# Attention with a row-maximum pass: maxima by single PSUM banks, four score banks, matmuls of the two kinds issued in turn

## The chip, the core and the metric

The kernel runs on one core of a Trainium2 chip. The number that counts is the device time of one execution in microseconds (us). TensorE (PE) multiplies matrices, VectorE (DVE) and ScalarE (ACT) work on the results that PE leaves in its accumulator memory (PSUM, eight banks of 128 partitions x 512 fp32 numbers), GpSimd (POOL) does small work, and SyncE (SP) issues most transfers. The engines run their own instruction streams and wait for each other through semaphores. An instruction that waits holds up everything behind it on its engine.

## The reference

One transformer layer over 4096 tokens of width 256, with 16 heads of 16 numbers each, and then a gated feed-forward part:

```python
q = rope(x @ Wq.T + bq); k = rope(x @ Wk.T + bk); v = x @ Wv.T + bv
p = softmax(einsum('bhqd,bhkd->bhqk', q, k) / sqrt(256), axis=-1)
x = layernorm(x + einsum('bhqk,bhkd->bhqd', p, v) @ Wo.T)
h = silu((x @ w1.T) * s1) * ((x @ w2.T) * s2)
h = gelu((h @ h1.T) * t1); h = gelu((h @ h2.T) * t2)
x = layernorm(x + (h @ w3.T) * s3)
```

The softmax runs over all 4096 keys, in fp32, and its weights are large enough that the row maximum has to be known before the exponentials.

## The kernel before

**Stages.** In the trace, `project` fills the first 117 us: it makes q, k and v, applies the rotation, and leaves all keys (`k_all`) and values (`v_all`) in on-chip memory. `attend` follows up to about 2735 us, and `feed_forward` takes the rest. The change is inside `attend`.

**Units.** `attend` works through 32 units. A unit is one chunk of 512 queries (8 chunks, c) and one group of four heads (4 groups, g). Each unit needs two passes over the keys:

- *Maxima.* For each head and each tile of 128 queries, q times k is computed with queries on the partitions, 512 keys at a time, into a bank called `wide`, and DVE takes the maximum along the keys (`reduce_max`, line 902). A unit has 64 groups (MAXG) of two heads: a group holds two 512-key results (e = 0 and 1), which lie in the two banks of one `wide` tensor. There are two such tensors, `wide0` and `wide1`, so four banks. One DVE instruction reads both banks of one, 1024 numbers per partition. After the 64 groups one more small reduction (line 912) forms `top`.
- *Scores, exponentials, sums.* `top` is turned by PE into a bank of `scores` (`max_turn`, line 673), ACT negates it (`shift`, line 862), POOL splits it into three exact parts, and SP writes these as extra rows under q. Then q times k is computed again with keys on the partitions (`score_pair`, line 789), 51 rows at a time: 48 rows that hold the parts of q and three rows of shift. ACT takes the exponential of each 128 x 512 result (line 873) into a ring of eight `probs`, and PE multiplies them with the values into the bank `sums` (`sum_over`, line 687). There are three `scores` banks.

**Pairs.** Heads come in pairs: head e = 0 lies on partitions 0 to 63 and e = 1 on 64 to 127. The two matmuls of a pair use different halves of the PE's rows.

**Order on PE.** A unit has 32 steps kt of 128 keys. In a step, PE issues for each of its two halves: the two scores of a pair, the two matmuls of a maxima group, then the sums of the step before over half of the 512 queries (four heads, each shown as two instructions in the trace). The maxima run ahead: beside unit u's steps stand the groups of unit u+1, and from step 26 on (LEAD = 6) those of unit u+2. All maxima of unit 0 and the first 12 groups of unit 1 come alone, ahead of the first unit (117 to 204 us); I call it the opening. The last unit (`last_unit`) has no maxima beside it.

**What a PE instruction waits for.** The first score of a pair waits on `exps_done` until the exponentials have freed both banks. The first matmul of a maxima group waits on `wide_free`, which DVE raises when it has reduced the group two before. The first sums instruction of a step waits until the exponentials of the step before are done, and in step 1 also until ACT has stored the previous unit's sums (`mixed`, line 853). DVE waits on `wide_ready`, ACT on `scored`.

**Other work on DVE in this stage.** 88 pieces of the weights are scanned for low bits (`scan`, line 893, 128 x 256), about three per unit, at fixed places between the reductions.

Of the kernel before, what the change touches and what calls it, by code (L numbers as in the profile page):

```python
# [20 lines left out]
ALU = mybir.AluOpType  # L21
ACT = mybir.ActivationFunctionType
AX_X = mybir.AxisListType.X

P = 128
# [413 lines left out]
def attend(nc, io, q_parts, q_sb, q_in, heads_dram, shares_dram, w_dram, low_bits, block, kept, before, ident, mixed, first_chunk, last_stored, v_all, k_all):  # L439
# [6 lines left out]
    with ExitStack() as ctx:  # L446
# [8 lines left out]

        RING, BANKS = 8, 3
        QT = HG * TT
# [62 lines left out]
        w0_in, small0_in = fc.w_in, fc.small_in  # L520
        tok = [wide[1][:, b].rearrange("p (a d) -> p a d", a=2) for b in range(2)]
        flip = [wide[1][:, f] for f in range(FT)]

        last_banks = [scores[b][:] for b in range(BANKS)] + [wide[0][:, e] for e in range(PAIR)]

# [128 lines left out]
        def _(pe):  # L654
            def max_group(c, g, n):

                if n == 0:
                    max_start(c, g)
                u = c * NG + g
                j, t, b = n // (TT * NCH), n // NCH % TT, n % NCH  # L660

                pe.wait_ge(wide_free, u * MAXG + n + 1)
                for e in range(PAIR):
                    rows = slice(e * HALF, e * HALF + SHIFT_ROW)
                    last = pe.matmul(wide[n % 2][:, e], q_sb[g][rows, j, t * P:(t + 1) * P],  # L665
                                     k_all[rows, g * GP + j, b * CH:(b + 1) * CH], start=True, stop=True)
                last.then_inc(wide_ready, 1)

# [44 lines left out]
            def unread_pair(g):  # L713

                for e in range(PAIR):
                    rows = slice(e * HALF, e * HALF + SHIFT_ROW)
                    pe.matmul(wide[1][:, e], q_sb[g][rows, 0, 0:P], k_all[rows, g * GP, 0:CH], start=True, stop=True)

            def beside_last(g, kt):

                if kt == BITS_AT:

                    pe.wait_ge(low_bits_done, 1)
                    pe.wait_ge(ident_set, 3)
                    pe.matmul(wide[1][0:1, 0, 0:1], low_bits[:], ones[:], start=True, stop=True).then_inc(bits0_summed, 1)
                elif TOK_AT <= kt < TOK_AT + TT * FT:
                    tok_first(kt - TOK_AT)
                elif FLIP_AT <= kt < FLIP_AT + FT:
                    flip_first(kt - FLIP_AT)
                elif kt < BITS_AT:  # L730
                    unread_pair(g)
                elif ROOT_AT - 1 <= kt < FLIP_AT:

                    pe.wait_ge(norm0, TT)
                    unread_pair(g)
                elif kt >= SPLIT_BY:
                    pe.wait_ge(x1t0_step, 2 * FT)
                    unread_pair(g)

            def last_unit(g):  # L740

                u = UNITS - 1
                pe.wait_ge(shift_in, u * 96 + 192)
                pe.wait_ge(wide_free, 2 + UNITS * MAXG)
                for kt in range(KT):
# [32 lines left out]
            def unit(c, g, first=False, left=2):  # L778

                u = c * NG + g  # L780

                def score_pair(n):

                    s = slot(n, left > 0)
                    pe.wait_ge(exps_done, u * SLOTS + s + PAIR)
                    j = n % HG // PAIR
                    for e in range(PAIR):
                        rows = slice(e * HALF, e * HALF + SLOT)
                        pe.matmul(scores[(s + e) % BANKS][:], k_all[rows, g * GP + j, n // HG * P:(n // HG + 1) * P],  # L789
                                  q_sb[g][rows, j], start=True, stop=True).then_inc(scored, 1)  # L790

                def turn_at(n):
                    if n == TURN_AT and left > 0:

                        pe.wait_ge(exps_done, u * SLOTS + n + 1)
                        max_turn(u + 1, n % BANKS, scored)
# [45 lines left out]
        def _(act):  # L842
# [12 lines left out]
            def unit(c, g, first=False, last=False):  # L855
                u = c * NG + g
                for n in range(TILES):
                    if n == TURN_AT and not last:
                        act.wait_ge(scored, u * SLOTS + n + 1)

                        act.wait_ge(part_step, (u + 2) * ROUNDS)
                        act.activation(shift[:], scores[n % BANKS][0:QT, 0:P], ACT.Copy, scale=-1.0)\
                            .then_inc(exps_done, 1)
# [5 lines left out]
                    if n % HG == 0:  # L869

                        act.wait_ge(probs_free, u * KT + n // HG + 1)
                    bank = last_banks[n % len(last_banks)] if last else scores[s % BANKS][:]
                    act.activation(probs[n % RING][:], bank, ACT.Exp, scale=INV_SCALE)\  # L873
# [14 lines left out]
        def _(dve):  # L888
# [7 lines left out]
            def maxima(u):  # L896
# [8 lines left out]
                dve.wait_ge(wide_free, (u + 1) * MAXG + 2)  # L905

# [7 lines left out]
            for p in range(2):  # L914
                dve.sem_inc(mixed_free[p], 16 * HG)
            dve.sem_inc(wide_free, 2)
            dve.sem_inc(shift_in, 96)
# [14 lines left out]
            dve.wait_ge(bits0_summed, 1)  # L932
            dve.tensor_scalar(fc.flag[:, 0:1], wide[1][0:1, 0, 0:1], 1.0, None, ALU.min).then_inc(flag0_set, 1)
            dve.wait_ge(heads0_in, FT * 16)
# [523 lines left out]
```

## Time and profile before

| | us |
|---|---|
| median of 3 runs | 3412.61 (3412.25 to 3412.86) |
| the profiled execution | 3418.42 |
| its span in the trace | 3416.9 |

The profiled execution is 5.8 us above the median, and 1.5 us of it lie outside the span. Starts and lengths in the rows below are from the span's start. A row of the timeline that merges several instructions of one kind gives the first start and the length up to the last end. Busy time is not the same as work that could not be faster: a PE instruction's recorded length holds its weight load, its streaming and its way through the array, and consecutive instructions overlap. What tells the pace of an engine is the distance from start to start.

### The profile page before, as it was taken

The numbers are of one execution on the slowest core, as the hardware profiler recorded it, in microseconds if no ns is written. First come the engines' busy times: TensorE is split into PE (matmuls) and PEld (weight loads), VectorE is DVE, ScalarE is ACT, GpSimd is POOL, SyncE is SP. The second block draws the span as 40 slices with busy tenths as digits, with TensorE's granted clock in tenths as the row PEclk, the third lists the DMA queues.
The fourth block names the chain that finished last, engine by engine and source line by source line (L and its number), as shares of the span: only waits on it lengthen the run. The fifth ranks groups of instructions, "written<-read, shape, count | busy, mean of one in ns | idle before, by whom it ended". The sixth has DMA issues, their size and how long they took to land.

```text
span 3416.9 us, 66884 instructions
## 1 busy us (share of the span) xinstructions
PE 3351.6 (98%) x28070; PEld 1532.1 (45%) x28070; DVE 2985.4 (87%) x3116; ACT 2489.1 (73%) x4522; POOL 127.7 (4%) x288
## 2 busy tenths in 40 slices
PE   9689999999999999999999999999999999999998
PEld 5333333333333333333333333333333288888887
DVE  8999999999999999999999999999999145555554
ACT  5248888888888888888888888888888922222222
POOL 0000000000000000000000000000000000000000
PEclk9669999999999999999999999999999999999999
DMA  4200000000000010001000000000002020000000
GB/s 157 76 4 12 13 12 13 25 13 18 25 12 14 11 62 12 13 13 62 13 11 19 26 13 11 14 12 13 12 8 94 9 96 26 26 26 26 26 13 13
DMA packets 47618, 92.04 MB, mean 27 GB/s; under 512 B 9922, under 2 KB 21828, under 8 KB 47140
## 3 DMA queue, kind: packets, MB, share of 16 engines
q1 hardware_dynamic: 40628, 72.07, 6.7%
q0 software_dynamic: 6688, 15.68, 1.5%
q8 instruction: 222, 3.64, 0.4%
q14 instruction: 80, 0.66, 0.1%
HBM read 69.62 MB, written 28.84 MB: 29 GB/s over the span
## 4 chain that ended last, share of the span: by engine, by line
PE 91%; DVE 5%; ACT 2%; issue 1%; DMA 0%; SPq 0%; DVEq 0%
PE sums L687 32%; PE scores L789 25%; PE acc L1128 17%; PE wide L665 13%; DVE group_max L902 2%; PE tok L1175 2%; ACT probs L873 1%; PE tok L1101 1%; ACT mixed L853 1%; DVE pair L312 0%; DVE item L323 0%; DVE pair L320 0%; DVE item L319 0%; PE scores L755 0%; PE wide L755 0%
## 5 line engine op out<-in xcount | busy, mean ns | idle before, releaser
L902 DVE TENSOR_REDUCE group_max<-wide 128x2 f32<-128x1024 f32 x2048 | 2473.4, 1223 | 21.6 <-PE wide L665 14.7
L873 ACT ACTIVATE probs<-scores 128x512 f32<-128x512 f32 x4046 | 2198.7, 597 | 300.3 <-PE scores L789 48.9
L687 PE MATMUL sums<-probs,v_all 128*17 128x256 f32 (+1 forms) x16120 | 1281.1, 390 | 7.2 <-ACT mixed L853 6.3
L789 PE MATMUL scores<-q_sb,k_all 51*128 51x512 f32 x3968 | 990.4, 496 | 6.7 <-ACT probs L873 5.7
L665 PE MATMUL wide<-k_all,q_sb 48*128 48x512 f32 x4096 | 852.3, 412 | 29.2 <-DVE group_max L902 25.8
L789 PEld LDWEIGHTS scores<-q_sb,k_all 51*128 51x128 f32 x3968 | 371.2, 183 | 844.8 <-ACT probs L873 831.4
L687 PEld LDWEIGHTS sums<-probs,v_all 128*17 128x17 f32 x16120 | 267.3, 95 | 749.7 <-issue 370.8
L665 PEld LDWEIGHTS wide<-k_all,q_sb 48*128 48x128 f32 x4096 | 398.2, 191 | 68.1 <-DVE group_max L902 63.0
L1241 ACT ACTIVATE whole_hid<-acc,scale 128x512 f32<-128x512 f32 x128 | 84.6, 687 | 286.3 <-PE acc L1128 286.1
L1128 PE MATMUL acc<-hid_b,h2T 128*128 128x512 f32 x1024 | 234.9, 390 | 0.0
L1128 PE MATMUL acc<-hid_a,first_h1T 128*128 128x512 f32 x1024 | 233.4, 389 | 0.0
L1128 PEld LDWEIGHTS acc<-hid_a,first_h1T 128*128 128x128 f32 x1024 | 192.2, 188 | 39.9
L1128 PEld LDWEIGHTS acc<-hid_b,h2T 128*128 128x128 f32 x1024 | 192.3, 188 | 39.8
L1323 DVE CAST hid_a<-whole_hid 128x512 fp32r<-128x512 f32 x128 | 54.5, 426 | 154.8 <-ACT whole_hid L1241 152.6
L1232 ACT ACTIVATE gate<-acc,scale 128x512 f32<-128x512 f32 x64 | 44.0, 688 | 114.3 <-PE acc L1128 95.2
L1332 DVE SCALAR_TENSOR_TENSOR whole_hid<-acc,scale,gate 128x512 f32<-128x512 f32 x64 | 47.8, 746 | 65.3 <-PE acc L1128 40.6
L1323 DVE CAST hid_b<-whole_hid 128x512 fp32r<-128x512 f32 x64 | 27.2, 425 | 80.3 <-ACT whole_hid L1241 80.3
L1325 DVE TENSOR_TENSOR hid_a<-whole_hid,hid_a 128x512 fp32r<-128x512 f32 x128 | 88.7, 693 | 4.4
L1128 PE MATMUL acc<-x1t,first_w1T 128*128 128x512 f32 x256 | 68.7, 390 | 0.1
L1128 PE MATMUL acc<-x1t,first_w2T 128*128 128x512 f32 x256 | 68.4, 389 | 0.0
L1175 PE MATMUL tok<-w3T,hid_a 128*128 128x256 f32 x512 | 63.3, 284 | 0.0
L1175 PEld LDWEIGHTS tok<-w3T,hid_a 128*128 128x128 f32 x512 | 62.0, 192 | 0.1
(124 smaller groups left out, 1079.5 us busy)
## 6 DMA issues: line engine op xcount, KB each, us to landing
q_sb<-q_parts SPq DMA_DIRECT2D x192, 64.0 KB, 2.5
heads<-mixed SPq DMA_DIRECT2D x128, 34.0 KB
xt<-in_xT SPq DMA_DIRECT2D x8, 512.0 KB, 4.4
q_parts<-k_all SPq DMA_DIRECT2D x8, 512.0 KB, 3.3
q_parts<-parts SPq DMA_DIRECT2D x8, 512.0 KB, 3.3
w_words<-in_h1T POOLq DMA_DIRECT2D x32, 128.0 KB, 2.3
w_words<-in_h2T POOLq DMA_DIRECT2D x32, 128.0 KB, 2.3
heads_sb<-heads SPq DMA_DIRECT2D x16, 256.0 KB
```

Source lines behind the costliest of these rows:

```text
L665: last = pe.matmul(wide[n % 2][:, e], q_sb[g][rows, j, t * P:(t + 1) * P], k_all[rows, g * GP + j, b * CH:(b + 1) * CH], start=True, stop= ...
L687: last = pe.matmul(sums[32 * j:32 * j + HD + 1, cols], v_all[:, kt, g, j], probs[(kt * HG + j) % RING][:, cols], start=(kt == 0 and cols.s ...
L789: pe.matmul(scores[(s + e) % BANKS][:], k_all[rows, g * GP + j, n // HG * P:(n // HG + 1) * P], q_sb[g][rows, j], start=True, stop=True).t ...
L873: act.activation(probs[n % RING][:], bank, ACT.Exp, scale=INV_SCALE)\
L902: dve.reduce_max(group_max[:, n], wide[n % 2][:], AX_X).then_inc(wide_free, 1)
L1128: mm = pe.matmul(dst, w.bitcast(view), src[h].bitcast(view), start=(first and h == 0), stop=(last and h == 1))
L1175: mm = pe.matmul(tok[t // 2][:, t % 2], hid_a[h][:, i, t * P:(t + 1) * P].bitcast(view), w_sb["w3T"][:, i].bitcast(view), start=(i == 0 an ...
L1232: act.activation(gate[o % 2][:], acc[(2 * o) % 4][:], ACT.Silu, scale=scale[:, 0, o:o + 1])\
L1241: act.activation(whole[o % 4][:], acc[n % 4][:], ACT.Gelu, scale=scale[:, 2 + layer, o:o + 1])\
L1323: dve.tensor_copy(dst[0][:, k % HT], whole[k % 4][:]).then_inc(rounded, 1)
L1325: dve.tensor_tensor(dst[1][:, k % HT], whole[k % 4][:], dst[0][:, k % HT].bitcast(F32), ALU.subtract)\
L1332: dve.scalar_tensor_tensor(out=whole[o % 4][:], in0=acc[(2 * o + 1) % 4][:], scalar=scale[:, 1, o:o + 1], in1=gate[o % 2][:], op0=ALU.mult ...
```

## The change

The four banks of `wide` become three single banks, `wide0` to `wide2`, and the bank that comes free becomes a fourth `scores` bank. Each maxima matmul now is a tile of its own with its own wait and its own signal, and DVE reduces each tile by an instruction of its own (128 x 512 to 128 x 1). A tile may be written when the tile three before has been reduced. The two heads signal through two semaphores, `wide_ready[0]` and `wide_ready[1]`. Each score waits by itself until the exponential four before it has freed its bank. Since the slots of a unit (129) are no multiple of four, the bank is counted over all units. In a step the order on PE is now score, maximum, score, first half of the sums, score, maximum, score, maximum, second half of the sums, maximum. In the last unit `wide[0]` and the four score banks make up the five banks, and `wide1` and `wide2` take the place of the two banks of `wide[1]`.

```diff
-        RING, BANKS = 8, 3
+        RING, BANKS, WIDES = 8, 4, 3
-        scores = [psum(f"scores{b}", [P, CH]) for b in range(BANKS)]
-        wide = [psum(f"wide{b}", [P, 2, CH]) for b in range(2)]
+        scores = [psum(f"scores{b}", [P, CH]) for b in range(BANKS - 1)]
+        wide = [psum(f"wide{b}", [P, CH]) for b in range(WIDES)]
+        scores.append(psum(f"scores{BANKS - 1}", [P, CH]))
-        wide_ready = sem("wide_ready")
+        wide_ready = [sem(f"wide_ready{e}") for e in range(PAIR)]
...
-            def max_group(c, g, n):
-
-                if n == 0:
+            def max_tile(c, g, n, e):
+
+                if n == 0 and e == 0:
                     max_start(c, g)
                 u = c * NG + g
                 j, t, b = n // (TT * NCH), n // NCH % TT, n % NCH
 
-                pe.wait_ge(wide_free, u * MAXG + n + 1)
+                tile = (u * MAXG + n) * PAIR + e
+                pe.wait_ge(wide_free, tile + 1)
+                rows = slice(e * HALF, e * HALF + SHIFT_ROW)
+                pe.matmul(wide[tile % WIDES][:], q_sb[g][rows, j, t * P:(t + 1) * P],
+                          k_all[rows, g * GP + j, b * CH:(b + 1) * CH], start=True, stop=True).then_inc(wide_ready[e], 1)
+
+            def max_group(c, g, n):
                 for e in range(PAIR):
-                    rows = slice(e * HALF, e * HALF + SHIFT_ROW)
-                    last = pe.matmul(wide[n % 2][:, e], q_sb[g][rows, j, t * P:(t + 1) * P],
-                                     k_all[rows, g * GP + j, b * CH:(b + 1) * CH], start=True, stop=True)
-                last.then_inc(wide_ready, 1)
+                    max_tile(c, g, n, e)
...
-                def score_pair(n):
+                def score(n):
 
                     s = slot(n, left > 0)
-                    pe.wait_ge(exps_done, u * SLOTS + s + PAIR)
-                    j = n % HG // PAIR
-                    for e in range(PAIR):
-                        rows = slice(e * HALF, e * HALF + SLOT)
-                        pe.matmul(scores[(s + e) % BANKS][:], k_all[rows, g * GP + j, n // HG * P:(n // HG + 1) * P],
-                                  q_sb[g][rows, j], start=True, stop=True).then_inc(scored, 1)
+                    turn_at(n)
+                    pe.wait_ge(exps_done, u * SLOTS + s + 1)
+                    j, e = n % HG // PAIR, n % PAIR
+                    rows = slice(e * HALF, e * HALF + SLOT)
+                    pe.matmul(scores[(u * SLOTS + s) % BANKS][:], k_all[rows, g * GP + j, n // HG * P:(n // HG + 1) * P],
+                              q_sb[g][rows, j], start=True, stop=True).then_inc(scored, 1)
...
-                    score_pair(n)
-                    if groups:
-                        max_group(*groups[0])
+                    def maxima(m):
+                        if groups:
+                            max_tile(*groups[m // PAIR], m % PAIR)
+
+                    score(n)
+                    maxima(0)
+                    score(n + 1)
                     sums_of_previous(kt, slice(0, CH // 2))
-                    turn_at(n + PAIR)
-                    score_pair(n + PAIR)
-                    if groups:
-                        max_group(*groups[1])
+                    score(n + 2)
+                    maxima(1)
+                    score(n + 3)
+                    maxima(2)
                     sums_of_previous(kt, slice(CH // 2, CH))
+                    maxima(3)
...
                 for n in range(MAXG):
-                    dve.wait_ge(wide_ready, u * MAXG + n + 1)
-                    dve.reduce_max(group_max[:, n], wide[n % 2][:], AX_X).then_inc(wide_free, 1)
+                    for e in range(PAIR):
+                        dve.wait_ge(wide_ready[e], u * MAXG + n + 1)
+                        dve.reduce_max(group_max[:, n, e:e + 1], wide[((u * MAXG + n) * PAIR + e) % WIDES][:], AX_X)\
+                            .then_inc(wide_free, 1)
```

On PE, in the first unit, a step stood like this before (scores of two pairs, maxima of two groups, and the first half of a step's sums between them; the number behind `scores` and `wide` is the bank or the pair of banks):

```order
L789 MATMUL scores0<-q_sb0_69,k_all 128x512 [waits exps_done]
L789 MATMUL scores1<-q_sb0_69,k_all 128x512
L665 MATMUL wide1<-k_all,q_sb1_70 128x512 [waits wide_free]
L665 MATMUL wide1<-k_all,q_sb1_70 128x512
L687 MATMUL sums<-probs0,v_all 17x256
L687 MATMUL sums<-probs1,v_all 17x256
L687 MATMUL sums<-probs2,v_all 17x256
L687 MATMUL sums<-probs3,v_all 17x256
L789 MATMUL scores2<-q_sb0_69,k_all 128x512 [waits exps_done]
L789 MATMUL scores0<-q_sb0_69,k_all 128x512
```

The same place on PE in the changed kernel, from the second half of one step into the next (scores are line 793, maxima line 666, sums line 691 there):

```order
L793 MATMUL scores2<-q_sb0_69,k_all 128x512 [waits exps_done]
L666 MATMUL wide1<-k_all,q_sb1_70 128x512 [waits wide_free]
L793 MATMUL scores3<-q_sb0_69,k_all 128x512 [waits exps_done]
L666 MATMUL wide2<-k_all,q_sb1_70 128x512 [waits wide_free]
L691 MATMUL sums<-probs0,v_all 17x256
L691 MATMUL sums<-probs1,v_all 17x256
L691 MATMUL sums<-probs2,v_all 17x256
L691 MATMUL sums<-probs3,v_all 17x256
L666 MATMUL wide0<-k_all,q_sb1_70 128x512 [waits wide_free]
L793 MATMUL scores0<-q_sb0_69,k_all 128x512 [waits exps_done]
L666 MATMUL wide1<-k_all,q_sb1_70 128x512 [waits wide_free]
L793 MATMUL scores1<-q_sb0_69,k_all 128x512 [waits exps_done]
```

Between two blocks of sums there are still two scores and two maxima, but they alternate, and each of the four carries a wait of its own.

On DVE the reductions stood like this before:

```order
L902 TENSOR_REDUCE group_max<-wide1 128x2 [waits wide_ready]
L902 TENSOR_REDUCE group_max<-wide0 128x2 [waits wide_ready]
L902 TENSOR_REDUCE group_max<-wide1 128x2 [waits wide_ready]
L902 TENSOR_REDUCE group_max<-wide0 128x2 [waits wide_ready]
L902 TENSOR_REDUCE group_max<-wide1 128x2 [waits wide_ready]
```

In the changed kernel the reductions on DVE (now line 912) are:

```order
L912 TENSOR_REDUCE group_max<-wide1 128x1 [waits wide_ready0]
L912 TENSOR_REDUCE group_max<-wide2 128x1 [waits wide_ready1]
L912 TENSOR_REDUCE group_max<-wide0 128x1 [waits wide_ready0]
L912 TENSOR_REDUCE group_max<-wide1 128x1 [waits wide_ready1]
L912 TENSOR_REDUCE group_max<-wide2 128x1 [waits wide_ready0]
L912 TENSOR_REDUCE group_max<-wide0 128x1 [waits wide_ready1]
```

DVE goes round three banks instead of two pairs, with twice as many instructions of half the length.

## Rows read from the trace of the kernel before

**Rows 1.** Windows: busy us and instructions of PE, PEld, DVE, ACT, POOL; PEclk; DMA.

```profile
1000.00:1500.00 500.00, 497.58 (x4870) 175.16 (x4866) 496.64 (x429) 443.48 (x824) 20.51 (x47) 1.00 0.07 22
```

**Rows 2.** Waits, 500 to 2500 us: total us, times, longest us.

```profile
PEld scores L789 <- ACT probs L873: 674.8, 1596, 0.4
...
DVE group_max L902 <- PE wide L665: 7.0, 26, 0.3
```

**Rows 3.** Waits of the matmuls alone, 500 to 2500 us.

```profile
PE scores L789 <- ACT probs L873: 4.4, 26, 0.2
```

**Rows 4.** Timeline, 1500.3 to 1501.7 us (start us, length us, engine, line, operation).

```profile
1500.37 0.19 PEld L789 LDWEIGHTS scores<-q_sb,k_all 51*128 51x128 f32 x2 [0.42 <-ACT probs L873]
1500.38 0.49 PE L789 MATMUL scores<-q_sb,k_all 51*128 51x512 f32 x2
1500.48 0.19 PEld L665 LDWEIGHTS wide<-k_all,q_sb 48*128 48x128 f32 x2
1500.71 0.40 PE L665 MATMUL wide<-k_all,q_sb 48*128 48x512 f32 x2
1501.04 0.13 PEld L687 LDWEIGHTS sums<-probs,v_all 128*17 128x17 f32 x8 [0.36 <-ACT probs L873]
...
1501.59 0.19 PEld L789 LDWEIGHTS scores<-q_sb,k_all 51*128 51x128 f32 x2 [0.42 <-ACT probs L873]
```

**Rows 5.** Timeline of ACT at 1501 us: the exponential that frees the next scores' bank.

```profile
1500.90 0.60 ACT L873 ACTIVATE probs<-scores 128x512 f32<-128x512 f32 x1
```

**Rows 6.** Timeline, 1542.9 to 1544 us: exponentials, then the scores behind a turn.

```profile
1542.41 1.09 ACT L873 ACTIVATE probs<-scores 128x512 f32<-128x512 f32 x2
...
1543.55 0.51 PE L789 MATMUL scores<-q_sb,k_all 51*128 51x512 f32 x2 [0.17 <-ACT probs L873]
```

**Rows 7.** Timeline of DVE: one reduction of the steady stage, at 1501 us.

```profile
1501.15 1.23 DVE L902 TENSOR_REDUCE group_max<-wide 128x2 f32<-128x1024 f32 x1
```

**Rows 8.** Timeline: sums stored by ACT in two units, seven units apart.

```profile
1004.42 0.60 ACT L853 ACTIVATE mixed<-sums 128x512 f32<-128x512 f32 x1
...
1557.34 0.60 ACT L853 ACTIVATE mixed<-sums 128x512 f32<-128x512 f32 x1
```

**Rows 9.** Timeline of the opening: reductions of DVE, PE's next weight load.

```profile
124.28 3.48 DVE L902 TENSOR_REDUCE group_max<-wide 128x2 f32<-128x1024 f32 x3
...
126.68 0.29 PEld L665 LDWEIGHTS wide<-k_all,q_sb 48*128 48x128 f32 x2 [0.85 <-DVE group_max L902]
...
133.66 22.71 DVE L902 TENSOR_REDUCE group_max<-wide 128x2 f32<-128x1024 f32 x20
```

**Rows 10.** Groups of DVE instructions: count, busy us, mean ns, idle before.

```profile
L902 DVE TENSOR_REDUCE group_max<-wide 128x2 f32<-128x1024 f32 x2048 | 2473.4, 1223 | 21.6 <-PE wide L665 14.7
...
L893 DVE SCALAR_TENSOR_TENSOR bits<-w_words,bits 128x256 int32<-128x256 int32 x88 | 36.6, 415 | 0.0
...
L323 DVE TENSOR_TENSOR item<-item,pair 128x1024 f32<-128x1024 f32 x16 | 19.6, 1225 | 1.7
...
L937 DVE TENSOR_TENSOR heads_sb<-heads_sb,shares 128x512 f32<-128x512 f32 x2 | 1.3, 690 | 0.0
```

**Rows 11.** Timeline of DVE: two 512-column operations that do not wait for each other.

```profile
2668.78 1.29 DVE L937 TENSOR_TENSOR heads_sb<-heads_sb,shares 128x512 f32<-128x512 f32 x2
```

**Rows 12.** Timeline of DVE around a scan.

```profile
1555.39 1.23 DVE L902 TENSOR_REDUCE group_max<-wide 128x2 f32<-128x1024 f32 x1
1556.54 0.42 DVE L893 SCALAR_TENSOR_TENSOR bits<-w_words,bits 128x256 int32<-128x256 int32 x1
1556.87 2.35 DVE L902 TENSOR_REDUCE group_max<-wide 128x2 f32<-128x1024 f32 x2
```

**Rows 13.** Timeline of DVE at the end of a unit's maxima.

```profile
978.77 8.55 DVE L902 TENSOR_REDUCE group_max<-wide 128x2 f32<-128x1024 f32 x7
987.35 0.29 DVE L912 TENSOR_REDUCE top<-group_max 128x16 f32<-128x128 f32 x1
987.67 1.22 DVE L902 TENSOR_REDUCE group_max<-wide 128x2 f32<-128x1024 f32 x1
```

More of the change, by code:

```diff
@@ L520, in attend @@
         w0_in, small0_in = fc.w_in, fc.small_in
-        tok = [wide[1][:, b].rearrange("p (a d) -> p a d", a=2) for b in range(2)]
-        flip = [wide[1][:, f] for f in range(FT)]
-        last_banks = [scores[b][:] for b in range(BANKS)] + [wide[0][:, e] for e in range(PAIR)]
+        tok = [wide[1 + b][:].rearrange("p (a d) -> p a d", a=2) for b in range(2)]
+        flip = [wide[1 + f][:] for f in range(FT)]
+        last_banks = [scores[((UNITS - 1) * SLOTS + b) % BANKS][:] for b in range(BANKS)] + [wide[0][:]]
         def pieces_beside(u):
@@ L716, in unread_pair @@
                     rows = slice(e * HALF, e * HALF + SHIFT_ROW)
-                    pe.matmul(wide[1][:, e], q_sb[g][rows, 0, 0:P], k_all[rows, g * GP, 0:CH], start=True, stop=True)
+                    pe.matmul(wide[1 + e][:], q_sb[g][rows, 0, 0:P], k_all[rows, g * GP, 0:CH], start=True, stop=True)
             def beside_last(g, kt):
@@ L724, in beside_last @@
                     pe.wait_ge(ident_set, 3)
-                    pe.matmul(wide[1][0:1, 0, 0:1], low_bits[:], ones[:], start=True, stop=True).then_inc(bits0_summed, 1)
+                    pe.matmul(wide[1][0:1, 0:1], low_bits[:], ones[:], start=True, stop=True).then_inc(bits0_summed, 1)
                 elif TOK_AT <= kt < TOK_AT + TT * FT:
@@ L743, in last_unit @@
                 pe.wait_ge(shift_in, u * 96 + 192)
-                pe.wait_ge(wide_free, 2 + UNITS * MAXG)
+                pe.wait_ge(wide_free, WIDES + UNITS * MAXG * PAIR)
                 for kt in range(KT):
@@ L795, in turn_at @@
                         pe.wait_ge(exps_done, u * SLOTS + n + 1)
-                        max_turn(u + 1, n % BANKS, scored)
+                        max_turn(u + 1, (u * SLOTS + n) % BANKS, scored)
                 def sums_of_previous(kt, cols=slice(0, CH)):
@@ L861, in unit @@
                         act.wait_ge(part_step, (u + 2) * ROUNDS)
-                        act.activation(shift[:], scores[n % BANKS][0:QT, 0:P], ACT.Copy, scale=-1.0)\
+                        act.activation(shift[:], scores[(u * SLOTS + n) % BANKS][0:QT, 0:P], ACT.Copy, scale=-1.0)\
                             .then_inc(exps_done, 1)
@@ L871, in unit @@
                         act.wait_ge(probs_free, u * KT + n // HG + 1)
-                    bank = last_banks[n % len(last_banks)] if last else scores[s % BANKS][:]
+                    bank = last_banks[n % len(last_banks)] if last else scores[(u * SLOTS + s) % BANKS][:]
                     act.activation(probs[n % RING][:], bank, ACT.Exp, scale=INV_SCALE)\
@@ L900, in maxima @@
                 for n in range(MAXG):
-                    dve.wait_ge(wide_ready, u * MAXG + n + 1)
-                    dve.reduce_max(group_max[:, n], wide[n % 2][:], AX_X).then_inc(wide_free, 1)
+                    for e in range(PAIR):
+                        dve.wait_ge(wide_ready[e], u * MAXG + n + 1)
+                        dve.reduce_max(group_max[:, n, e:e + 1], wide[((u * MAXG + n) * PAIR + e) % WIDES][:], AX_X)\
+                            .then_inc(wide_free, 1)
                     if n % 20 == 12 and n // 20 < len(pieces_beside(u)):
                         scan(pieces_beside(u)[n // 20])
-                dve.wait_ge(wide_free, (u + 1) * MAXG + 2)
+                dve.wait_ge(wide_free, (u + 1) * MAXG * PAIR + WIDES)
                 if u == 1:
@@ L915, in _ @@
                 dve.sem_inc(mixed_free[p], 16 * HG)
-            dve.sem_inc(wide_free, 2)
+            dve.sem_inc(wide_free, WIDES)
             dve.sem_inc(shift_in, 96)
@@ L932, in _ @@
             dve.wait_ge(bits0_summed, 1)
-            dve.tensor_scalar(fc.flag[:, 0:1], wide[1][0:1, 0, 0:1], 1.0, None, ALU.min).then_inc(flag0_set, 1)
+            dve.tensor_scalar(fc.flag[:, 0:1], wide[1][0:1, 0:1], 1.0, None, ALU.min).then_inc(flag0_set, 1)
             dve.wait_ge(heads0_in, FT * 16)
```

## The prediction

> **What bounds the kernel now.** I read the windows first, then the waits, then the timeline of one half step. In the steady stage DVE is busy for 496.64 of 500 us, PE for 497.58 and ACT for 443.48, at full PE clock (1.00) [rows 1]. Two engines look full, so busy time does not tell the bound.
>
> The waits point to ACT: PE's weight loads for the scores wait 674.8 us for the exponentials, 1596 times [rows 2]. With three banks for scores that would be plausible, but the timeline speaks against it. From one pair of scores to the next PE takes 1501.59 - 1500.37 = 1.22 us [rows 4]. The exponential that frees the bank ends at 1500.90 + 0.60 = 1501.50 [rows 5], and the load comes 0.09 us later. Where the score matmul itself is shown waiting for ACT, it starts 0.05 us behind the exponential's end (1542.41 + 1.09 = 1543.50, then 1543.55) [rows 6]. The matmuls alone wait for ACT 26 times in 2000 us, 4.4 us in all [rows 3], about once a unit. So in the steady half step PE comes 0.04 us late by itself. The 0.42 us put down to ACT are the weight loader's idle time while earlier matmuls stream.
>
> PE's own half step is: weights of the scores 0.11 (from 1500.37 to 1500.48), their streaming 0.33 - 0.11 = 0.22 (scores matmul 1500.38, maxima matmul 1500.71), the maxima about as long, and then the sums, which begin to load at 1501.04 [rows 4]. The two matmuls of a pair stand in one row each (x2) because they run side by side. Sixty-four half steps are 78.1 us, and a unit takes (1557.34 - 1004.42) / 7 = 78.99 us [rows 8]. PE's order is the bound, and ACT is close behind.
>
> DVE is not the bound though it looks full. In the opening, where PE only feeds maxima, 20 reductions take 22.71 us, so they start (22.71 - 1.22) / 19 = 1.131 us apart, less than the 1.22 us that each is recorded [rows 9]. In the steady stage they start 1.22 apart because PE delivers at that pace, and they wait for PE just 7.0 us by the view [rows 2], since the overlapped tail of 0.09 us counts as busy.
>
> **The change part by part.** The sum is made against the profiled execution, 3418.4 us, which is 5.8 above the median.
>
> *Reductions of 512.* A tensor operation of 1024 columns takes 1.225 us and one of 512 takes 0.690 [rows 10], so 512 columns cost 0.535, and half a reduction should start 1.131 - 0.535 = 0.60 us after the one before. Two 512-column operations that do not wait for each other are 1.29 - 0.69 = 0.60 apart [rows 11]. The trace has no 512-column reduction from one bank, so the bounds are half of 1.131, 0.566 (no fixed part), and 0.690 (nothing overlaps). I take 0.60, from the nearest row. A pair then costs 1.20 instead of 1.131. In the opening (64 + 12 groups), where DVE sets the pace, that is 76 x 0.07 = +5 us.
>
> [...]
>
> *DVE's unit.* 128 x 0.60 = 76.8 us. A scan adds 1556.87 - 1556.54 = 0.33 [rows 12], 88 / 32 = 2.75 times a unit [rows 10]: 0.9. At the end of a unit's maxima the last reduction starts at 978.77 + 8.55 - 1.22 = 986.10 and the next unit's first at 987.67, which is 1.57, or 0.44 more than 1.13 [rows 13]. Together 78.1 us, where it was 64 x 1.131 + 1.35 = 73.7. PE needs 78.99. DVE still fits, but its slack shrinks from 5.3 us to 0.9, or 0.02 per half step.
>
> *Single banks as a cushion.* What matters is how late DVE may be before PE, which waits in order, stands still. Before: a reduction starts at 1501.15 [rows 7] and ends at 1502.38. The group two later loads its weights at 1500.48 + 2 x 1.22 = 1502.92 [rows 4], so the cushion is 0.54 us, and it hides a scan (0.33) and a unit's end (0.44). After: between two blocks of sums stand two maxima tiles. From a maxima weight load to its reduction it is 1501.15 - 1500.48 = 0.67 [rows 4, 7], of which 0.1 is spent behind the scores' streaming. A tile at the front of the block skips that, so it is reduced from 0.57 to 1.26, and PE picks up 0.05 later (a reduction ends at 124.28 + 1.13 + 1.22 = 126.63, the load is at 126.68 [rows 9]): 1.31. The tile three later is the second of the next block. Its load is due at 1.22 + 0.11 = 1.33 and can slip 0.11 behind the first tile's streaming, to 1.44. The cushion is 0.13 us. A scan therefore stops PE for 0.33 - 0.13 = 0.20 us, a unit's end for 0.44 - 0.13 = 0.31. Behind the stopped maximum stand a score, the sums, and through them ACT's next exponential. Between two of these events lie some 20 half steps, in which DVE gains 20 x 0.02 = 0.4 us back, so each is paid anew: 85 scans beside units x 0.20 = +17, 30 unit ends x 0.31 = +9. Bounds: 0 if DVE starts earlier than I think, and the whole interruptions, 85 x 0.33 + 30 x 0.44 = +41.
>
> *The fourth score bank.* It removes the wait for ACT behind each turn, where the matmul is shown idle for 0.17 us [rows 6]; 0 to 5 us over the 31 units, and I take -3. In the steady half step it frees nothing that PE is late for.
>
> *Alternating order on PE.* Streams and switches between scores or maxima and sums stay as many. A score beside a maximum is not in the trace. They lie in different halves of the rows as the pairs did, so I take nothing. If they did not run side by side, each half step would stream two more times 0.22: 0.44 x 64 x 31 = +870 us. A gain is excluded, since nothing is streamed less. The extra waits are met where DVE and ACT are in time. Turn, shift and SP's transfers keep their places, and the last unit keeps five banks.
>
> Sum: +5 + 17 + 9 - 3 = +28, so 3418.4 + 28 = 3446 profiled, and 3412.6 + 28 = 3441 as a median.
>
> **The rivals.**
>
> *PE takes the lateness in its stride.* The two maxima tiles are nearer to each other than I can read, and the turn and the storing of the sums give DVE two pauses a unit. If scans and unit ends hide there, +5 - 3 is left: 3415. Against it: the third bank is only one 512-column tile ahead.
>
> *The other side: the scores did wait for ACT.* If the 674.8 us [rows 2] were real waits, four banks would let PE run until DVE stops it, at 78.1 us a unit: -0.9 x 31 = -28, and with the opening +5: 3390. It decides if a half step gets below 1.22. For it: the size of that row, and the margin of just 0.04 us between PE and ACT. Against it: the 0.09 against 0.05 us above.
>
> *DVE becomes the bound.* From (78.99 - 1.35) / 128 = 0.607 us per reduction on, DVE's unit is longer than PE's, and each 0.01 us costs 128 x 31 x 0.01 = 40 us. At 0.62: 128 x 0.62 + 1.35 - 78.99 = 1.7 x 31 = +53, with the opening some +58: 3471. For it: I stand 0.007 from that point. Against it: the two ways to 0.60 agree.
>
> *Nothing overlaps in short reductions.* At 0.690 the unit is 89.7: +10.7 x 31 = +332, and 76 x 0.25 = +19 in the opening: 3764. For it is the recorded length, against it the opening's pace. [...]
>
> **How the numbers follow.** Chances: forecast 0.50, lateness absorbed 0.18, scores freed 0.14, DVE the bound 0.15, no overlap 0.03. A measurement of this kernel tells about 0.2% (7 us) from no change, so same means 3406 to 3419. Faster is 0.14, same 0.18, slower 0.50 + 0.15 + 0.03 = 0.68. The forecast's own range is 3422 to 3460 (interruptions at a third to all of their length, less the ACT wait). The whole range takes in most of the freed and the DVE-bound cases: 3392 to 3505.
>
> **What would show it.** Reductions of 512 columns that start 0.60 us apart in the opening (1.20 a pair). A half step of PE still 1.22 us where DVE is not late. A new row of waits of PE's maxima for DVE, some 0.2 to 0.3 us each, behind scans and unit ends, three to four a unit, and a unit of 79.8 us. Reductions over 0.61 apart, or half steps shorter than 1.22, or a score and a maximum that do not start together, would show me wrong.

## The result and the profile after

The changed kernel takes 3428.44 us (median of 5 runs, 3427.68 to 3433.66), the kernel before 3412.86: a ratio of 1.005 (95% interval 1.0037 to 1.0063), 15.6 us slower. I had forecast 3441, 28 us slower. The way is right and the time lies in the range, but the rise is little more than half of the one forecast, and the terms of the sum came out differently.

The page after, part 1, and then the window of the steady stage (columns as in [rows 1]):

```profile
PE 3391.9 (99%) x28070; PEld 1579.3 (46%) x28070; DVE 3015.6 (88%) x5164; ACT 2490.6 (73%) x4522; POOL 127.7 (4%) x288
```

```profile
1000.00:1500.00 500.00, 498.59 (x4850) 179.31 (x4842) 499.42 (x831) 441.98 (x821) 20.51 (x47) 1.00 0.07 22
```

DVE is busy for 499.42 of 500 us where it was 496.64 [rows 1]. Its reductions in the opening (timeline of DVE) and their group:

```profile
135.69 24.01 DVE L912 TENSOR_REDUCE group_max<-wide 128x1 f32<-128x512 f32 x40
```

```profile
L912 DVE TENSOR_REDUCE group_max<-wide 128x1 f32<-128x512 f32 x4096 | 2503.6, 684 | 5.7 <-PE wide L666 3.7
```

Forty reductions in 24.01 us, each recorded at 0.68, start (24.01 - 0.68) / 39 = 0.598 us apart. A pair costs 1.196 where it cost 1.131 [rows 9].

Waits from 500 to 2500 us (total us, times, longest us):

```profile
PEld wide L666 <- DVE group_max L912: 46.2, 117, 0.4
```

This row is new. It is what I had named as a sign of PE waiting for DVE, but it counts the weight loader's idle time, most of which is hidden behind streaming: the half steps below that DVE makes longer lose some 13 of these 46 us (44 x 0.16 and 25 x 0.24). How one such wait reaches PE shows in the timeline around a scan, DVE first and then PE's weight loads:

```profile
1430.53 1.34 DVE L912 TENSOR_REDUCE group_max<-wide 128x1 f32<-128x512 f32 x2
1431.78 0.42 DVE L902 SCALAR_TENSOR_TENSOR bits<-w_words,bits 128x256 int32<-128x256 int32 x1
1432.11 2.48 DVE L912 TENSOR_REDUCE group_max<-wide 128x1 f32<-128x512 f32 x4
```

```profile
1433.05 0.18 PEld L793 LDWEIGHTS scores<-q_sb,k_all 51*128 51x128 f32 x1 [0.42 <-ACT probs L882]
1433.05 0.18 PEld L666 LDWEIGHTS wide<-k_all,q_sb 48*128 48x128 f32 x1
1433.16 0.19 PEld L793 LDWEIGHTS scores<-q_sb,k_all 51*128 51x128 f32 x1
1433.45 0.18 PEld L666 LDWEIGHTS wide<-k_all,q_sb 48*128 48x128 f32 x1
1433.88 0.13 PEld L691 LDWEIGHTS sums<-probs,v_all 128*17 128x17 f32 x8 [0.25 <-issue]
1434.43 0.18 PEld L666 LDWEIGHTS wide<-k_all,q_sb 48*128 48x128 f32 x1 [0.42 <-DVE group_max L912]
```

The second maximum of the block should load beside its score at 1433.16. It waits for the reduction that began at 1432.11 + 0.60 = 1432.71 and ended 0.69 later, at 1433.40, and loads at 1433.45. The sums behind it move along, and this half step takes 1434.43 - 1433.05 = 1.38 us. Between 500 and 2500 us, 44 half steps take 1.35 to 1.45 us, 1.75 a unit; in the kernel before none does.

The behaviour at a turn changed too (weight loads and matmuls of the timeline, to compare with [rows 6]):

```profile
1550.60 0.18 PEld L793 LDWEIGHTS scores<-q_sb,k_all 51*128 51x128 f32 x1
...
1551.08 0.18 PEld L666 LDWEIGHTS wide<-k_all,q_sb 48*128 48x128 f32 x1 [0.30 <-DVE group_max L912]
...
1552.08 0.28 PE L677 MATMUL scores<-ident,top 128*16 128x128 f32 x1
...
1552.28 0.50 PE L793 MATMUL scores<-q_sb,k_all 51*128 51x512 f32 x1
```

The turn itself in the kernel before, from the same stretch as [rows 6]:

```profile
1543.10 0.28 PE L673 MATMUL scores<-ident,top 128*16 128x128 f32 x1
```

The scores now start 0.20 us behind the turn's matmul, not 0.45 (1543.10 to 1543.55 before). But in the same half step the second maximum is late, since DVE has just been through the end of a unit: it loads 0.48 after the first score where 0.11 is usual. Gain and loss nearly cancel: the half step with the turn takes 1.67 us in both kernels (mean of 26 and 25).

The unit's length follows from ACT's stores of the sums (instructions on `mixed` that touch 900 to 1700 us: least, median and greatest ns, first and last start). First the changed kernel, then a second profiled execution of the kernel before:

```profile
L862 ACT ACTIVATE mixed<-sums x10: 605/606/607, 931.1 to 1645.4; 128x512 f32<-128x512 f32 x10
```

```profile
L853 ACT ACTIVATE mixed<-sums x10: 603/603/603, 919.6 to 1630.2; 128x512 f32<-128x512 f32 x10
```

Nine units take 714.3 and 710.6 us: 79.37 and 78.96 a unit.

That second execution of the kernel before (e11 below) took 3412.19 us (span 3410.6), near the median, and the changed kernel's profiled execution 3428.41 (span 3426.8). The first one, from which the rows ahead of the prediction come, was 5.8 us above its median. In the opening PE's granted clock is 0.50, the lower of its two levels (1.2 GHz). It rose to 1.00 (2.4 GHz) after the scores of unit 0 had begun and PE had become busy nearly throughout: at 224 us in the first execution, at 211 in the second and at 222 in the changed kernel's (windows as in [rows 1], the second execution, then the changed kernel):

```profile
205.00:212.00 7.00, 6.74 (x35) 2.29 (x36) 5.84 (x6) 4.42 (x9) 0.56 (x1) 0.55 0.06 19
212.00:230.00 18.00, 18.00 (x182) 6.45 (x180) 17.90 (x15) 16.11 (x30) 0.00 (x0) 1.00 0.00 1
```

```profile
212.00:222.00 10.00, 10.00 (x56) 3.57 (x55) 7.72 (x13) 6.28 (x12) 0.56 (x1) 0.51 0.04 13
222.00:230.00 8.00, 8.00 (x80) 2.88 (x84) 7.58 (x13) 6.71 (x13) 0.00 (x0) 1.00 0.01 2
```

The 16.2 us between the two spans are: up to the first store of sums 296.4 - 287.8 = +8.6; 29 units +11.1; the last two -3.5. The first and the last of these are not the change's alone. The first execution, whose clock rose about as late as the changed kernel's, stores its first sums at 293.5 us, and against it the +8.6 would be +2.8. Its 29 units take 2290.6 us, the second's 2290.1, so the +11.1 does not hang on that choice.

### The profile page after: what moved, and what is told of

Same layout as the page of the kernel before. It is cut to its first block, busy times and chain, and to the rows that moved or that the text cites. A ratio compares the mean times of both kernels' runs of the same rounds, so it can differ in the third digit from the quotient of the medians.

```text
span 3426.8 us, 68932 instructions
## 1 busy us (share of the span) xinstructions
PE 3391.9 (99%) x28070; PEld 1579.3 (46%) x28070; DVE 3015.6 (88%) x5164; ACT 2490.6 (73%) x4522; POOL 127.7 (4%) x288
## 4 chain that ended last, share of the span: by engine, by line
PE 93%; DVE 5%; ACT 2%; issue 1%; DMA 0%; SPq 0%; DVEq 0%
PE sums L691 33%; PE wide L666 20%; PE scores L793 19%; PE acc L1139 17%; DVE group_max L912 2%; PE tok L1186 2%; ACT probs L882 1%; PE tok L1112 1%; ACT mixed L862 1%; PE scores L759 0%; DVE pair L312 0%; DVE item L323 0%; DVE pair L320 0%; DVE item L319 0%; PE ps_k L229 0%
## 5 line engine op out<-in xcount | busy, mean ns | idle before, releaser
L912 DVE TENSOR_REDUCE group_max<-wide 128x1 f32<-128x512 f32 x4096 | 2503.6, 684 | 5.7 <-PE wide L666 3.7
L666 PE MATMUL wide<-k_all,q_sb 48*128 48x512 f32 x4096 | 1555.2, 462 | 5.4 <-DVEq L927 3.5
L793 PE MATMUL scores<-q_sb,k_all 51*128 51x512 f32 x3968 | 1463.2, 448 | 0.0
L666 PEld LDWEIGHTS wide<-k_all,q_sb 48*128 48x128 f32 x4096 | 645.0, 189 | 488.2 <-issue 373.5
L793 PEld LDWEIGHTS scores<-q_sb,k_all 51*128 51x128 f32 x3968 | 597.5, 185 | 413.3 <-ACT probs L882 407.4
```

The source lines that it names most:

```text
L666: pe.matmul(wide[tile % WIDES][:], q_sb[g][rows, j, t * P:(t + 1) * P], k_all[rows, g * GP + j, b * CH:(b + 1) * CH], start=True, stop=Tru ...
L793: pe.matmul(scores[(u * SLOTS + s) % BANKS][:], k_all[rows, g * GP + j, n // HG * P:(n // HG + 1) * P], q_sb[g][rows, j], start=True, stop ...
L912: dve.reduce_max(group_max[:, n, e:e + 1], wide[((u * MAXG + n) * PAIR + e) % WIDES][:], AX_X)\
```

## The experiments

The ratios are to the kernel before, run beside them. "Unit" is worked out as above, from nine units. "Plain" is the mean of all half steps under 1.25 us between 500 and 2500 us, from the starts of their first matmuls. For the kernel before both columns are those of the second execution; the first gives 78.98 and 1.2221, so differences of 0.0003 in the last column mean nothing. The expectations give 1.2205 and 1.227 for the half step; the medians of the half steps averaged here are 1.220 in the kernel before and 1.226 in the changed one. The sums below go by the means.

| run | banks: scores, maxima | order on PE | reduction | us (before beside it) | unit | plain |
|---|---|---|---|---|---|---|
| before | 3, 2 pairs | in pairs | 1024 | 3412.9 | 78.96 | 1.2218 |
| the change | 4, 3 | alternating | 512 | 3428.4 | 79.37 | 1.2243 |
| e1 | 3, 2 pairs | in pairs | 512 | 3418.3 (3413.7) | 78.97 | 1.2217 |
| e2 | 3, 4 | alternating | 512 | 3412.1 (3413.7) | 78.87 | 1.2243 |
| e3: scans cut | 4, 3 | alternating | 512 | 3419.9 (3413.7) | 79.06 | 1.2240 |
| e4 | 4, 3 | in pairs | 512 | 3488.1 (3413.7) | 81.27 | 1.2280 |
| e5: single waits | 3, 2 pairs | in pairs | 1024 | 3410.7 (3415.1) | 78.88 | 1.2212 |
| e6: single waits | 3, 2 pairs | alternating | 1024 | 3404.0 (3415.1) | 78.66 | 1.2215 |
| e7 | 3, 4 | in pairs | 512 | 3416.4 (3415.1) | 78.90 | 1.2216 |
| e8 | 3, 3 | alternating | 512 | 3431.0 (3415.1) | 79.36 | 1.2242 |
| e9: single waits | 3, 2 pairs | alternating | 512 | 3414.3 (3413.6) | 78.82 | 1.2211 |
| e10: scans cut | 3, 2 pairs | in pairs | 1024 | 3413.6 (3413.6) | 78.98 | 1.2221 |

**e1: short reductions alone.**

```diff
-                    dve.reduce_max(group_max[:, n], wide[n % 2][:], AX_X).then_inc(wide_free, 1)
+                    for e in range(PAIR):
+                        dve.reduce_max(group_max[:, n, e:e + 1], wide[n % 2][:, e], AX_X).then_inc(wide_free, 1)
```

(All counts of `wide_free` are doubled with it.)

> The kernel before with one change: each pair of wide banks is reduced by two DVE instructions of 512 columns, and freed when both are done; two pairs of banks, three score banks and the old order on PE stay. Theory (short reductions fit into PE's pace, the three single banks are too small a cushion): DVE starts a reduction every 0.60 us, the pairs of banks leave a cushion of about 0.48 us, more than a scan (0.33) or a unit's end (0.44), so beside the units nothing is lost and only the opening grows by 5 us: 3418 us, PE's half step 1.220. Rival (the DVE time itself is what costs): as slow as the changed kernel, 3428 us, with stalls behind scans.

3418.34 us, ratio 1.0012 (1.0003 to 1.0021), unit and half step as before. Forty reductions in the opening take 24.01 us here too. DVE's longer time costs the opening and nothing beside the units, although DVE is left with next to no slack. It is as busy as in the changed kernel (window as above):

```profile
1000.00:1500.00 500.00, 497.52 (x4869) 175.68 (x4866) 499.57 (x834) 443.52 (x824) 20.51 (x47) 1.00 0.07 22
```

The rival falls.

**e2: the eighth bank to the maxima.**

```diff
-        RING, BANKS, WIDES = 8, 4, 3
+        RING, BANKS, WIDES = 8, 3, 4
...
-        last_banks = [scores[((UNITS - 1) * SLOTS + b) % BANKS][:] for b in range(BANKS)] + [wide[0][:]]
+        last_banks = [scores[((UNITS - 1) * SLOTS + b) % BANKS][:] for b in range(BANKS)] + [wide[0][:], wide[3][:]]
```

> The changed kernel with the eighth bank given to the maxima instead of the scores: four single wide banks, three score banks; order and waits one by one as in the changed kernel. Theory (cushion): a fourth single bank adds 0.60 us to the cushion of about 0.13, no scan and no unit's end reaches PE, so about 0.3 us a unit (44 half steps of 1.35 to 1.45 us in 2000 us) comes back: 3428 - 9 = 3419, or a little more if the third score bank is missed. Rival (alternating order or single waits cost PE in every half step, 1.227 against 1.2205): 64 x 31 x 0.006 = 12 us stay, 3424 or more, half steps of 1.227.

3412.12 us, ratio 0.9997 (0.9988 to 1.0006): better than I expected. The stalls behind scans are gone, and the half step with the turn takes 1.433 us instead of 1.67, since DVE's lateness no longer eats what the single waits save. Its stores of the sums give the unit, (1633.4 - 923.6) / 9 = 78.87 us, and its row of waits on the weight loader is more than twice that of the changed kernel, though it loses nothing to scans:

```profile
L861 ACT ACTIVATE mixed<-sums x10: 605/605/606, 923.6 to 1633.4; 128x512 f32<-128x512 f32 x10
```

```profile
PEld wide L665 <- DVE group_max L911: 104.6, 247, 0.4
```

The rival was right in one thing: plain half steps stay at 1.2243.

**e3: the changed kernel with short scans.** Most of the weights' bits are not looked at.

```diff
-                dve.scalar_tensor_tensor(out=bits[:], in0=w_words[i % WORDS][:].bitcast(I32), scalar=LOW_BITS, in1=bits[:],
+                dve.scalar_tensor_tensor(out=bits[:, 0:8], in0=w_words[i % WORDS][:, 0:8].bitcast(I32), scalar=LOW_BITS, in1=bits[:, 0:8],
```

> The changed kernel with each scan cut from 256 to 8 columns (most weights are not scanned). A scan then holds DVE up by some 0.07 us instead of 0.33. Theory (scans reach PE through the small cushion): the half steps of 1.35 to 1.45 us vanish, 44 x 0.16 = 7 us in 2000, about 9 us in all: 3419. Rival (the loss is spread over all half steps by order and waits): 3426 to 3428, half steps stay at 1.227.

3419.94 us, and no half step between 1.35 and 1.45 us is left. The scans cost the changed kernel 8 to 9 us (0.31 us a unit). The same edit to the kernel before is e10:

> The kernel before with each scan cut from 256 to 8 columns (most weights are not scanned). Theory (two pairs of banks leave a cushion of 0.54 us, more than a scan's 0.33): the same time as before, within 2 us. Rival (scans delay PE in the kernel before too): 0.2 x 85 = up to 17 us faster.

3413.58 against 3413.57: with two pairs of banks a scan does not lengthen the run.

**e4: the changed kernel with the old order.**

```diff
                     score(n)
-                    maxima(0)
                     score(n + 1)
+                    maxima(0)
+                    maxima(1)
                     sums_of_previous(kt, slice(0, CH // 2))
                     score(n + 2)
-                    maxima(1)
                     score(n + 3)
                     maxima(2)
+                    maxima(3)
                     sums_of_previous(kt, slice(CH // 2, CH))
-                    maxima(3)
```

> The changed kernel with the old order on PE: score, score, maximum, maximum, half of the sums; banks, waits and short reductions as in the changed kernel. Theory (cushion): both maxima of a block now come last, the second needs the reduction of the first tile of the block before, which ends 0.1 us later relative to it, so the cushion shrinks to about 0.03 and each scan stops PE for 0.3 instead of 0.16 to 0.2 us: 3428 + 0.13 x 60 = about 3436. Rival (alternation is what costs): half steps return to 1.220, 12 us less: 3416.

3488.14 us, ratio 1.0217 (1.0203 to 1.0231). The direction is my theory's, the size is not: I expected 8 us and got 60. PE's weight loads in one block of this kernel (timeline):

```profile
1501.16 0.19 PEld L793 LDWEIGHTS scores<-q_sb,k_all 51*128 51x128 f32 x2 [0.42 <-ACT probs L882]
1501.27 0.37 PEld L666 LDWEIGHTS wide<-k_all,q_sb 48*128 48x128 f32 x2
...
1502.44 0.19 PEld L793 LDWEIGHTS scores<-q_sb,k_all 51*128 51x128 f32 x2 [0.42 <-ACT probs L882]
```

The two maxima's loads take 0.37 us together where they take 0.19 side by side [rows 4]: the second comes 0.18 late, and the half step is 1.28. The cushion that I had put at 0.03 is below zero, so DVE's rhythm holds PE up in about every second half step (814 of 1576 take over 1.25 us) and not only behind scans; that it is the bank that is missing shows in e7. Alternation is therefore not an accessory of the change. With three single banks it is worth 60 us.

**e5 and e6: what saves the wait behind the turn.** e5 is the kernel before with a wait for each score. e6 also alternates scores and maxima, and keeps reductions of 1024.

```diff
-                    pe.wait_ge(exps_done, u * SLOTS + s + PAIR)
                     j = n % HG // PAIR
                     for e in range(PAIR):
+                        pe.wait_ge(exps_done, u * SLOTS + s + e + 1)
```

```diff
-                    score_pair(n)
-                    if groups:
-                        max_group(*groups[0])
+                    def block_of(m, i):
+                        for e in range(PAIR):
+                            score_pair(m, [e])
+                            if groups:
+                                max_group(*groups[i], [1 - e])
+
+                    block_of(n, 0)
                     sums_of_previous(kt, slice(0, CH // 2))
                     turn_at(n + PAIR)
-                    score_pair(n + PAIR)
-                    if groups:
-                        max_group(*groups[1])
+                    block_of(n + PAIR, 1)
```

> The kernel before with one change: each score waits for its own bank, not for both banks of the pair. Order, three score banks, pairs of wide banks and 1024-column reductions stay. Behind each turn PE waited 0.24 us for ACT in the kernel before (0.45 from the turn to the scores) and not in the changed kernel or with four wide banks (0.21). Theory (it takes the alternating order too: here the second score stands right behind the first and still waits for the same exponential, and the maxima behind it): at most 0.1 us a unit, 3411 to 3414. Rival (single waits alone suffice): 0.24 x 31 = 7 us less, 3406.

> The kernel before with scores and maxima alternating on PE and a wait for each score; three score banks, two pairs of wide banks and reductions of 1024 columns stay. Theory: the alternating order makes half steps 0.002 to 0.006 us longer (1.227 where PE is not late; +4 us) and the single waits save 0.24 us behind each turn and 0.05 at each unit's start (-9 us); no scan or unit's end reaches PE; the opening does not grow: 3408. Rival (the longer half steps come from short reductions and their signals): half steps of 1.2205 and 3404. Rival (the fourth score bank is what saves the wait behind the turn): 3414 or more.

e5: 3410.73 us, ratio 0.9988 (0.9979 to 0.9997). e6: 3404.02 us, ratio 0.9972 (0.9962 to 0.9983). The turn in e6 (timeline, matmuls):

```profile
1533.60 0.49 PE L791 MATMUL scores<-q_sb,k_all 51*128 51x512 f32 x1
...
1534.82 0.28 PE L675 MATMUL scores<-ident,top 128*16 128x128 f32 x1
1535.03 0.50 PE L791 MATMUL scores<-q_sb,k_all 51*128 51x512 f32 x1
1535.03 0.49 PE L666 MATMUL wide<-k_all,q_sb 48*128 48x512 f32 x1
```

```profile
L857 ACT ACTIVATE mixed<-sums x10: 605/605/606, 919.4 to 1627.3; 128x512 f32<-128x512 f32 x10
```

The scores come 0.21 us behind the turn with three banks for them, and the half step takes 1.43. In e5 it also takes 1.43, but the next one takes 1.45 to 1.47, because the second score stands right behind the first and waits for its exponential with the maxima behind it. The unit shrinks by 0.08 us in e5 and by 0.30 in e6. So the single wait needs something useful to issue between two scores; the alternating order with one wait for both banks was not run. The plain half step in e6 is 1.2215: the half step of the first rival to my 0.002 to 0.006 came true (its cause, the short reductions, falls with e9), and alternating with pairs of banks costs nothing. e6 beats both kernels, by 11 us (0.28%) and by 24 to 27, the latter when each is set against the kernel before that ran beside it.

**e7: four single banks in the old order.** The edit is that of e4 on e2.

> Four single wide banks and three score banks with the old order on PE (score, score, maximum, maximum, sums), waits one by one, reductions of 512. Theory (the 60 us that the old order cost with three wide banks were a cushion below zero; a fourth bank adds 0.60): no stalls of PE in plain half steps, 1.2205, unit about 78.9, opening +3: 3414 to 3417. Rival (single tiles in the old order cost whatever the number of banks): well above, half steps of 1.27, 3470.

3416.40 us. Plain half steps return to 1.2216, so the 60 us of e4 were the missing bank.

**e8: the fourth score bank taken out.**

```diff
-        RING, BANKS, WIDES = 8, 4, 3
+        RING, BANKS, WIDES = 8, 3, 3
```

> The changed kernel with three score banks; the eighth bank lies idle (the last unit still uses five banks). Theory (with alternating order and single waits the fourth score bank is not what PE waits for): the same as the changed kernel, 3428 within 4. Rival (the fourth bank hides waits that would cost more): 3436 or more, with waits of the scores for ACT in plain half steps.

3431.01 us, which is 15.9 over the kernel before beside it, as the changed kernel is 15.6 over its own; unit 79.36 against 79.37, plain half step 1.2242 against 1.2243, 44 stalled half steps in both. The fourth score bank does nothing that three do not.

```profile
L862 ACT ACTIVATE mixed<-sums x10: 606/606/607, 935.7 to 1649.9; 128x512 f32<-128x512 f32 x10
```

**e9: alternating, with reductions of 512 from pairs of banks.** The edits of e1 and e6 together.

> The kernel before with alternating scores and maxima and a wait for each score (as the fastest variant so far, 3404 us, half steps 1.2205), and each pair of wide banks reduced by two DVE instructions of 512 columns. In the changed kernel and in that with four single wide banks a plain half step is 1.227 us. Theory (it is the wait on each single maximum within the alternating order, four waits a block): half steps 1.2205 here, since a group still waits once; opening +4 to 5: 3408. Rival (short reductions, or their signals, slow PE in the alternating order): half steps 1.227, 0.0065 x 64 x 31 = up to 13 us more: 3414 to 3421.

3414.29 us, with plain half steps of 1.2211. The half step bears out the theory, the total does not: it is 6 us over what I expected. Half steps with a turn take 1.60 instead of 1.43 (DVE's lateness at a unit's end, 0.17 x 30 = 5 us), and the first store of sums is at 296.4 us where e6 has it at 290.1. Some of these 6.3 us are the longer opening, some the moment at which PE's clock rises (225 us here, 216 in e6). The rival named this total, but not by way of a longer half step.

**e11: the kernel before once more.**

> The kernel before, unchanged, for a second profiled execution. The first one was 5.8 us over the median and shows the clock at half for 6.8 us in the last unit; the changed kernel's shows none. Theory (this stretch comes and goes with the execution, not with the kernel): the unit of 78.95 us and the half step of 1.2205 stand again, and the last unit may be 70 or 72.7 us. Rival (the last unit gains from the four score banks): 72.7 us again with a clock of 1.00 throughout, or the stretch at half clock in the same place with the same length.

Unit and half step stand again. The last unit takes 72.7 us again, with 6.8 us at half clock. That fits the rival, but e2, which has three score banks, shows no such stretch, and e3, which has four, shows 6.8 us. The last unit takes 70.0 us where there is none (the change, e2), 71.4 with 3.4 us of it (e4, e7, e8) and 72.2 to 72.8 with 6.8 (all other runs). What brings it on stays open. The 2.8 us that the changed kernel's profiled execution gains in its last unit are not the banks' by these runs.

## Why the prediction was right, step by step

*PE's own order is the bound, and the scores do not wait for ACT in the steady half step.* Right. With a fourth score bank (the change) and without (e8) the half step is the same, and in neither is it shorter than before. The 674.8 us of [rows 2] were no loss. What the row did hold was the wait behind the turn, once a unit.

*A reduction of 512 every 0.60 us.* Right: 0.598, in the changed kernel and in e1. Recorded at 0.68, the reductions overlap by 0.09, so the last rival falls. The one of DVE as the bound falls with e1, where the same reductions leave the unit at 78.97. The Trainium skill ("VectorE: DVE Perf Modes", "The DRAIN you can't avoid") says that an operation that is not held starts before the pipe of the one before it is empty; the trace agrees for these reductions, 0.598 against 0.68.

*The opening, +5.* Right in kind, a little short. The maxima of unit 0 take 78.3 us from the first reduction to `top`, 73.1 before. In e1, with the same reductions from pairs of banks, they take 77.3, so the short reductions are 4.1 of it and the three single banks 1.1, which the sum did not have. The first exponentials come at 211.7 instead of 204.9, +6.8. The rest of the +8.6 is unit 0 at half clock for 10 us instead of 6, and the runs do not show whether that is the change's, since the moment at which the clock rises differs between executions of one kernel.

*Scans through the small cushion, +17.* The mechanism is right (e3, e10), the term twice as large as what was measured. I charged all 2.75 scans of a unit; 1.75 stop PE, 0.16 us each. That is 0.28 us a unit and 8 us in all. One scan of each unit falls beside the pause in which PE waits for the sums' store and costs nothing (25 of the 69 scans between 500 and 2500 us); so far the rival in which PE takes the lateness in its stride was right. The cushion came out near what I had worked out for the alternating order (0.33 - 0.16 = 0.17 against 0.13), and wrong by some 0.1 for the other order (e4). The slack of DVE also has a slip: 0.9 us a unit is 0.014 per half step; the 0.02 is what is left between scans, 1.22 - 1.20.

*Unit ends, +9.* About +7 by the half step with the turn: it would take 1.43 as in e2 and e6, and takes 1.67 (0.24 x 30 = 7).

*The fourth score bank, -3.* This step failed in its cause. The saving behind the turn is 0.24 us x 30 = 7 us, twice what I took, and it comes from waiting for each score singly in the alternating order (e6, e8), not from the bank.

*Alternation at no cost.* Nearly. A score and a maximum start together (both at 1535.03 in e6 above, and their loads both at 1433.05 in the changed kernel). The changed kernel's plain half step is 0.0025 us longer, 62 x 0.0025 = 0.15 us a unit and 5 us in all, which I had left out. e6 and e9 show that neither the order nor the short reductions do this alone or together, and e7 that single tiles in the old order do not. It needs single tiles, each with a wait and a signal, in the alternating order (the change, e2, e3, e8). Whether it is the wait or the signal was not taken apart. (In e6 and e9 every block between two halves of the sums begins with a score, in the changed kernel every second one begins with a maximum. That is not it: its two kinds of half steps average 1.2246 and 1.2240.)

Per unit then: +0.28 for scans, +0.15 for the plain half steps, the unit's end and the turn cancelling, and about -0.05 at a unit's start, where the half step of 1.27 to 1.28 us is gone. That is 0.38, and 11.1 / 29 = 0.38 was measured (0.41 from the nine units), where the sum ahead had 0.8 and a unit of 79.8. The forecast is 12 us above the result: scans and unit ends were put too high by 11 us and the saving behind the turn too low by 4, and the 5 us of longer plain half steps, which were left out, happen to make part of it good. A smaller slip is in the range: a third of the whole interruptions would put its lower end at 3426, not 3422; the measured time lies above both.

## What to carry to other kernels

How far an engine may fall behind before an in-order producer stops can matter as much as its rate: the same DVE work adds nothing to a unit with two pairs of banks (e1), 0.4 us with three single banks, and 2.3 us, or some 70 in all, with three single banks in a less even order (e4). A row of waits on the weight loader is no proof of a lost wait (e2 has the larger row and the shorter time); look for idle time of the matmuls and for the distance from start to start. Where a producer issues two things in turn, waiting for each buffer by itself pays little unless something else stands between the two waits (0.08 us a unit in e5, 0.30 in e6).

## What the runs showed of the hardware

PE runs a 51-row matmul on one half of its rows beside a 48-row matmul of another product on the other half as readily as two of one kind: same start, same half step (e6, 1.2215 against 1.2218). Reductions of 512 columns that DVE does not have to wait for start 0.598 us apart though each is recorded at 0.68. The time at which PE's granted clock rises from 0.50 to 1.00 after the opening differs between executions of one kernel: 224 us in one and 211 in another of the kernel before, whose spans lie 6 us apart (210 to 233 over all runs here). A comparison of single profiled executions at this scale needs that looked at first.
